# Feed-forward's last rows added in the next block, first attention unit prepared sooner, gate logits by column groups, and fourteen products of ones at the start

### What does this kernel compute?

```python
x = x + _L0_xattn_ref(_layernorm(x), ctx, ...)     # per sequence, softmax, layer norm over all, relu
x = x + _L0_ffn_ref(_layernorm(x), ...)            # fp8: gelu(x Wg) * (x Wu), then Wl
x = x + _L1_xattn_ref(_layernorm(x), ctx, ctx, gamma)
# _L1_ffn_ref on the layer-normed rows:
scores = xf @ gate_w.T + gate_b + bias             # 8 logits for each row: the gate logits
top_scores, top_idx = top_k(scores, 2)
gates = softmax(top_scores)
h = silu(einsum('td,ehd->teh', xf, w1) + b1)
y = einsum('teh,edh->ted', h, w2) + b2             # each row's two experts, weighted by its gates
```

### Which lines change?

Four things. (1) Fourteen bf16 products of ones with 512 columns are issued on TensorE ahead of the first batch; nothing reads them. (2) The last tile of the feed-forward is left in PSUM bank `SM`, which now lives through both blocks; the next block's ScalarE copies it to `carried` and GpSimd adds it to `X` there. (3) The maxima of unit 0 are made earlier in the last group, in two pairs of PSUM banks by turns, and the keys and queries of unit 1 are split in the feed-forward block. (4) For units 3 to 15 the gate logits are made as four fp32 products, each with 32 weight columns (the gate weights, padded with zeros) and 128 moving columns, into four groups of 32 partitions; ScalarE copies that, and one more fp32 product with 8 columns, in a turn of its own on the banks `B`, sums the four. The last three logits are made as before. The core of the diff:

```diff
+WARM = 14
...
-    def __init__(self, nc, st, D):
+    def __init__(self, nc, st, D, SM):
         def ps(name, shape):
             return st.enter_context(nc.psum_tensor("ps_" + name, shape, F32))
 
         self.R = [ps(f"r{k}", [P, D]) for k in range(2)]
         self.A = ps("a", [P, 2, D])
-        self.ST = [ps(f"st{k}", [P, D]) for k in range(2)]
-        self.PV, self.SM = ps("pv", [P, D]), ps("sm", [P, D])
+        self.S = ps("st", [P, 2, D])
+        self.ST = [self.S[:, k, :] for k in range(2)]
+        self.PV, self.SM = ps("pv", [P, D]), SM
 
 
...
+            pe.wait_ge(ones_ok, 1)
+            wide_ones = ones_b[:, None, :].to_broadcast([P, TC, P])
+            for k in range(WARM):
+                pe.matmul(ST[k % 2][:, :], ones_b[:, :], wide_ones, start=True, stop=True)
...
-            pe.wait_ge(ones_ok, 3)
...
-        MAXIMA_AT, ROWS_AT = (2, 16, 22, 29, 35, 42, 48, 55), 62
+        MAXIMA_AT, ROWS_AT = (1, 6, 11, 16, 21, 26, 31, 36), 46
+        pairs = [banks.A, banks.S]
...
-                wait(pe, F.max_ok, k)
+                if k == 1:
+                    pe.wait_ge(gate_ok, NG * HC)
+                wait(pe, F.max_ok, k - 1)
                 for n in range(2):
                     of_head = slice(F.DH * (2 * half + n), F.DH * (2 * half + n) + F.DH)
-                    mm = pe.matmul(TPF[:, n, :], F.parts[of_head, 2, j * P:(j + 1) * P], F.parts[of_head, 0, :], start=True, stop=True)
+                    mm = pe.matmul(pairs[k % 2][:, n, :], F.parts[of_head, 2, j * P:(j + 1) * P], F.parts[of_head, 0, :], start=True, stop=True)
...
-                    if not more and r == G - 1:
+                    if not more and r == 2:
+                        F.high_keys(act, F.parts1, 1)
                         act.wait_ge(F.rows_ps, 1)
                         act.activation(F.mrow[:, :], TPF[0:F.HU * F.TC, 0, 0:P], ACT.Copy).then_inc(F.mrow_ok, 1)
+                    if not more and r == G - 1:
+                        F.high_queries(act, F.parts1, 1)
+                        break
...
-                        dve.tensor_reduce(F.negm[:, 2 * (k % 2):2 * (k % 2) + 2, k // 2], TPF[:, :, :], AX.X, ALU.max, negate=True)\
+                        dve.tensor_reduce(F.negm[:, 2 * (k % 2):2 * (k % 2) + 2, k // 2], pairs[k % 2][:, :, :], AX.X, ALU.max, negate=True)\
                             .then_inc(F.max_ok, 1)
-                        if k == 1:
-                            F.queries(dve, X, 1)
+                    F.queries(dve, X, 1)
...
+                    if not more and r == 2:
+                        F.low_keys(pool, F.parts1, 1)
+                    if not more and r == G - 1:
+                        F.low_queries(pool, F.parts1, 1)
+                        break
...
+    PARTS, GROUP, SUMMED_AT = 256, P // FC, 14
...
+            if s == SUMMED_AT and u >= 3:
+                turn["logits", u - 3] = len(turn)
...
-    for j in range(NU):
+    for j in range(NU - 3, NU):
...
-        gw, gb = sb("gw", [P, FC, E]), sb("gb", [P, 2, E])
+        gw, gb = sb("gw", [P, FC, GROUP]), sb("gb", [P, 2, E])
+        parts_sum, of_expert = sb("parts_sum", [P, P]), sb("of_expert", [P, E])
...
+        carried = sr[:, 0:D // 2].bitcast(BF16)
...
-                    mm = pe.matmul(B[t % 2][:, LOGITS:LOGITS + E], xt[:, f, :], gw[:, f, :], start=f == 0, stop=f == FC - 1)
+                    mm = pe.matmul(B[t % 2][:, LOGITS:LOGITS + E], xt[:, f, :], gw[:, f, 0:E], start=f == 0, stop=f == FC - 1)
                 return mm
+
+            def logit_parts(j, t):
+                pe.wait_ge(b_ok, done("turned", j))
+                for f in range(FC):
+                    of_chunk = slice(GROUP * f, GROUP * f + GROUP)
+                    mm = pe.matmul(B[t % 2][of_chunk, PARTS:PARTS + P], gw[:, f, :], xt[:, f, :], start=True, stop=True)
+                return mm
+
+            def summed_logits(j):
+                t = turn["logits", j]
+                if j == 0:
+                    pe.wait_ge(start_ok, 3)
+                pe.wait_ge(b_ok, t - 1)
+                pe.matmul(B[t % 2][:, LOGITS:LOGITS + E], parts_sum[:, :], of_expert[:, :], start=True, stop=True).then_inc(b_ps, 1)
...
-                    mm = logits(u - 3, t)
+                    mm = logit_parts(u - 3, t) if u < NU else logits(u - 3, t)
...
+                    pe.wait_ge(carried_ok, 1)
...
+                    if 2 * i + 2 == SUMMED_AT and u >= 3:
+                        summed_logits(u - 3)
...
+            def scores_out(j, t):
+                return act.activation(score[:, j, :], B[t % 2][:, LOGITS:LOGITS + E], ACT.Copy)
+
+            def summed_out(j):
+                t = turn["logits", j]
+                act.wait_ge(b_ps, t + 1)
+                scores_out(j, t).then_inc(b_ok, 1)
+
...
-                if 0 <= u - 3 < NU:
-                    ins = act.activation(score[:, u - 3, :], B[t % 2][:, LOGITS:LOGITS + E], ACT.Copy)
+                if 0 <= u - 3 < NU - 3:
+                    ins = act.activation(parts_sum[:, :], B[t % 2][:, PARTS:PARTS + P], ACT.Copy)
+                if NU - 3 <= u - 3 < NU:
+                    ins = scores_out(u - 3, t)
...
-                    act.wait_ge(b_ps, done("logits", j - 1))
+                    act.wait_ge(b_ps, done("mix", j + 2))
...
-            F.high_keys(act, parts[1], 1)
-            F.high_queries(act, parts[1], 1)
+            act.activation(carried[:, :], SM[:, :], ACT.Copy).then_inc(carried_ok, 1)
...
+                    if 2 * i + 2 == SUMMED_AT and u >= 3:
+                        summed_out(u - 3)
...
+                    dve.tensor_reduce(of_expert[:, :], ident_f[:, :].rearrange("p (f e) -> p e f", f=FC)[:, 0:E, :], AX.X, ALU.add).then_inc(start_ok, 1)
...
+                if u + 3 == NU - 1:
+                    dve.wait_ge(x_ok, 1)
...
-            keys(1)
-            queries(1)
...
+            pool.wait_ge(carried_ok, 1)
+            pool.tensor_tensor(X[:, NU - 1, :], X[:, NU - 1, :], carried[:, :], ALU.add).then_inc(x_ok, 1)
...
+            pool.memset(gw[:, :, E:GROUP], 0.0).then_inc(const_ok, 1)
```

More of the change, by code:

```diff
@@ L147, in latent_attention @@
         x_ok = [sem(f"x{k}") for k in range(3)]
+        mrow_zero = sem("mrow_zero")
         theta_in, out_in, norm_in, ones_ok, wo_in = (sem(n) for n in ("theta_in", "out_in", "norm_in", "ones_ok", "wo_in"))
@@ L391, in _ @@
             act.wait_ge(out_in, 64)
-            act.wait_ge(ones_ok, 3)
+            act.wait_ge(mrow_zero, 1)
             def step(i, par, half, now, back, back2, more):
@@ L618, in _ @@
             constants(pool)
-            pool.memset(mrow[:, :], 0.0).then_inc(ones_ok, 2)
+            pool.memset(mrow[:, :], 0.0).then_inc(mrow_zero, 1)
             def row_rstd(i):
@@ L1032, in __init__ @@
         self.a_ps, self.max_ok, self.rows_ps, self.mrow_ok = (sem(n) for n in ("aps", "max", "rows", "mrow"))
+        self.carried_ok, self.x_ok = sem("carried"), sem("x")
     def load_keys(self, sp, ctx_in, u):
@@ L1251, in __init__, with head_attention @@
         self.width = D + 16
-def head_attention(nc, spent, F, T, X, R, ident_f, ones_f, neg_half, ctx_in, ctxt_in, gamma_in, b1, gate_w, gate_b, gate_bias, slots_x, cleared, out, out_rows, copied, EW, ident_b, D, DH, E, TILES):
+def head_attention(nc, spent, F, T, SM, X, R, ident_f, ones_f, neg_half, ctx_in, ctxt_in, gamma_in, b1, gate_w, gate_b, gate_bias, slots_x, cleared, out, out_rows, copied, EW, ident_b, D, DH, E, TILES):
     HU = P // DH
@@ L1355, in head_attention @@
         B = [ps(f"b{k}", [P, D]) for k in range(2)]
-        PV, SM = ps("pv", [P, D]), ps("sm", [P, D])
+        PV = ps("pv", [P, D])
         spare = mine[:, :, :, :].rearrange("p a b e -> p (a b e)")
@@ L1396, in head_attention @@
         ready_ok = sem("ready")
+        carried_ok, x_ok = F.carried_ok, F.x_ok
         sent = [sem(f"sent{k}") for k in range(KEPT)]
         block = st.enter_context(nc.Block(no_gpsimd_drain=True))
+        carried = sr[:, 0:D // 2].bitcast(BF16)
         def weights_at(u, c, h):
@@ L1433, in _ @@
             F.load_keys(sp, ctx_in, 3)
-            sp.dma_start(gw[:, :, :], gate_w.rearrange("(c p) e -> p c e", p=P)).then_inc(w_in, 16)
+            sp.dma_start(gw[:, :, 0:E], gate_w.rearrange("(c p) e -> p c e", p=P)).then_inc(w_in, 16)
             sp.dma_start(gb[:, 0, :], gate_b.to_broadcast([P, E])).then_inc(w_in, 16)
@@ L1564, in _ @@
                     pe.wait_ge(w_in, 48)
-                    pe.wait_ge(const_ok, 7 + KEPT)
+                    pe.wait_ge(const_ok, 8 + KEPT)
                 for i in range(CYCLES):
@@ L1989, in _ @@
                 if u == 3:
-                    dve.wait_ge(const_ok, 7 + KEPT)
+                    dve.wait_ge(const_ok, 8 + KEPT)
+                    dve.tensor_reduce(of_expert[:, :], ident_f[:, :].rearrange("p (f e) -> p e f", f=FC)[:, 0:E, :], AX.X, ALU.add).then_inc(start_ok, 1)
                     dve.wait_ge(w_in, 48)
@@ L1993, in _ @@
```

(9 more changed lines are left out.)

### Where does the old version spend its time?

How to read it: one execution, slowest core, us unless ns; L and a number is a source line. 1 busy time by engine, 2 the same in 40 slices (tenths; PEclk the granted TensorE clock), 3 DMA queues, 4 the chain that set the end, 5 groups by cost and what they waited for, 6 DMA issues and landing times.

```text
span 757.7 us, 14381 instructions
## 1 busy us (share of the span) xinstructions
PE 716.9 (95%) x4257; PEld 302.8 (40%) x4285; DVE 571.8 (75%) x1108; ACT 410.4 (54%) x764; POOL 364.5 (48%) x356
## 2 busy tenths in 40 slices
PE   4999999999999999899999999999998898999995
PEld 2444544444444444212222223222224555555553
DVE  4689999796876868588888898899857666555553
ACT  2555454663646556258777776777776433222221
POOL 4676555113011041355765558776675664433433
PEclk9999999999999999989999999999999999999998
DMA  8999980017264498134343344453565799998985
GB/s 304 386 142 218 293 330 0 1 39 273 100 236 176 152 311 291 46 102 107 89 118 100 98 107 113 136 158 83 171 210 115 165 184 143 133 133 128 134 113 70
DMA packets 114182, 117.51 MB, mean 155 GB/s; under 512 B 54840, under 2 KB 78264, under 8 KB 113856
## 3 DMA queue, kind: packets, MB, share of 16 engines
q1 hardware_dynamic: 103008, 94.48, 43.1%
q0 software_dynamic: 10384, 22.02, 18.0%
q10 hardware_dynamic: 720, 0.13, 0.1%
HBM read 43.61 MB, written 59.56 MB: 136 GB/s over the span
## 4 chain that ended last, share of the span: by engine, by line
PE 29%; DMA 13%; issue 8%; DVE 3%; POOL 2%; POOLq 1%; ACT 1%; DVEq 0%; ACTq 0%
PE l_b L1538 9%; PE l_sm L1557 7%; PE l_pv L1549 7%; DMA out<-t_room,t_tag 6%; DMA out<-l_pvs,t_tag 4%; PE l_a L1479 3%; DMA out<-l_sums,t_tag 2%; DVE l_negm L1771 2%; PE l_b L1492 2%; PE l_b L1529 1%; DMA out<-l_r,t_tag 1%; POOLq L1230 1%; PE l_b L1486 1%; ACT t_room L1679 1%; POOL slots_x L2127 0%
## 5 line engine op out<-in xcount | busy, mean ns | idle before, releaser
L1679 ACT ACTIVATE t_room<-l_b 128x512 f32<-128x512 f32 x256 | 139.0, 595 | 35.9 <-PE l_b L1538 33.7
L1771 DVE TENSOR_REDUCE l_negm<-l_a 128x2 f32<-128x1024 f32 x64 | 75.1, 1219 | 9.4 <-PE l_a L1479 9.2
L1157 PE MATMUL l_a<-w1h,h_stack 128*128 x312 | 76.7, 314 | 3.1 <-DVE l_stack L1210 1.7
L1186 ACT ACTIVATE l_stack<-l_stack 128x352 f32<-128x352 f32 x39 | 19.4, 497 | 105.7 <-DVE l_stack L1210 104.8
L1771 DVE TENSOR_REDUCE h_negm<-l_a 128x2 f32<-128x1024 f32 x56 | 65.9, 1220 | 9.7 <-PE l_a L1479 9.6
L1549 PE MATMUL l_pv<-t_room,l_vt 128*32 128x512 f32 x512 | 69.1, 612 | 0.1
L1557 PE MATMUL l_sm<-t_room,ones_f 128*32 128x512 f32 x512 | 68.2, 604 | 0.0
L852 PE MATMUL ps_r<-f_xt,wg 128*128 128x512 fp8e4 x256 | 65.7, 379 | 0.0
L852 PE MATMUL ps_st<-f_xt,wg 128*128 128x512 fp8e4 x256 | 65.7, 379 | 0.0
L1001 POOL TENSOR_TENSOR X<-X,f_y 128x512 f32<-128x512 f32 x16 | 20.6, 1284 | 79.3 <-ACT f_y L902 79.3
L1240 POOL DMA_INDIRECT out<-t_room,t_tag x20 | 31.7, 1586 | 47.1 <-DVE t_room L1225 34.8
(11 more groups left out here) (302 smaller groups left out, 1560.4 us busy)
## 6 DMA issues: line engine op xcount, KB each, us to landing
slots_x<-empty SPq DMA_DIRECT2D x8, 2376.0 KB, 11.0
slots_x<-empty SPq DMA_DIRECT2D x7, 2112.0 KB, 16.6
h_stack<-h_wide SPq DMA_DIRECT2D x96, 64.0 KB
l_stack<-h_wide SPq DMA_DIRECT2D x96, 64.0 KB
f_stage<-in_w SPq DMA_DIRECT2D x8, 704.0 KB, 7.2
f_stage<-in_w SPq DMA_DIRECT2D x8, 512.0 KB
h_wide<-in_ctx SPq DMA_DIRECT2D x16, 256.0 KB
l_vt<-in_ctx_t SPq DMA_DIRECT2D x16, 256.0 KB, 3.1
```

The source lines that it names most:

```text
L1157: mm = pe.matmul(self.HP[i % 2][:, 0:self.H], T.xt[i % T.AHEAD][:, xp * self.FC + f, :], self.w1[wp][:, bass.ds(e, 1), f * self.H:(f + 1) ...
L1679: act.activation(weights_at(u, c, h)[:, :], B[t % 2][:, :], ACT.Exp, scale=SCALE).then_inc(b_ok, 1)
L1771: dve.tensor_reduce(negm[u % 2][:, 2 * half:2 * half + 2, j], A[half][:, :, :], AX.X, ALU.max, negate=True)\
```

### What were the times without the change?

| | |
|---|---|
| time, median of 3 | 758.33 us (755.49 to 758.91) |
| profiled execution: its own time | 759.41 us |
| profiled execution: span | 757.7 us |
| TensorE busy | 716.9 us (95%) |
| VectorE busy | 571.8 us (75%) |
| ScalarE busy | 410.4 us (54%) |
| GpSimd busy | 364.5 us (48%) |
| mean granted TensorE clock | 0.991 |

### Faster or slower?

The edit hardly moved the run time (-0.33%).

The changed kernel takes 756.08 us (median of 20; before 758.43 us, 20 runs): ratio 0.9967, 95% interval 0.9952 to 0.9981. It is 2.4 us faster, where 8.5 us were forecast, and 756.08 us lies above the range of 746 to 754.5 us. One of the changed kernel's 20 executions took 958.68 us at a mean granted clock of 0.706 and is left out of the ratio; the median of the other 19 is 756.04 us. In a later set of 12 executions beside 17 of the kernel before, the ratio was 0.9978 (0.9961 to 0.9995).

A forecast was written before the change was run, and what follows sets the result against it. The prediction took TensorE to bound the kernel nearly everywhere. Savings of 1.9 us at the start, 3.5 us between the blocks and 3.1 us in units 3 to 15 took 758.3 us to 749.8 us, range 746 to 754.5.

The forecast's parts named there:

- The products of ones at the start: Start of the kernel: the first batch's four fp32 instructions run at full speed from the beginning, saving 1.9 us.
- The step between the blocks: Between the blocks: unit 1's maxima start about 2.7 us sooner and the hole between their runs shrinks 0.8 us; 3.5 us together.
- The column groups: Gate logits of units 3 to 15: less TensorE time even with the summing product and stall, 0.24 us a unit, 3.1 us.
- The sum, 8.5 us at the end: Whole kernel: savings of 1.9, 3.5 and 3.1 us add up to 8.5 us off 758.3 us, giving 749.8 us.
- The strongest way to slower: Units 3 to 15: the summing turn stalls TensorE 1 us in each of 13 units, giving 761.5 us; chance of slower 0.03.

### Why the prediction missed: three true savings, summed to the end past a hand-over that VectorE bounds

**Main cause.** The change does make TensorE reach the experts 5.5 us sooner (568.91 against 574.44 us), but by the fourth expert tile only 0.8 us of that is left in the profiled run. Two things take it: waiting for VectorE's chain (1.9 us, all that the column-group logits had won) and, in that trace, 10.2 us of low clock behind the waits (2.8 us more).

1. The hand-over from the attention units to the experts waits for VectorE and GpSimd. A serial chain (small table instructions, the result of unit 14, its addition to `X`, its statistics and normalising) sets when TensorE may go on. The column-group logits, which make TensorE faster, do not move that chain. Counted from a point in unit 2, ahead of the first of them, VectorE is at unit 14's result after 212.3 to 213.2 us in five traces with them and after 212.4 to 213.2 us in four with the old logits, while TensorE is at the first expert tile after 211.9 to 212.9 us and 214.0 to 214.8 us. So TensorE waits 1.30 us for the normalised rows, and 1.00 us for the first expert tile's hidden rows. From the first tile to the fourth it takes 15.9 to 16.0 us in four of the five, and 13.9 to 14.2 us in the four with the old logits: the gain is waited away. Eleven products of ones put into the waits do not change that (15.88 us in both traces).
2. After those waits the granted clock fell to 0.50 (the 1.2 of the 1.2 and 2.4 GHz levels), for 10.2 us in one trace of the changed kernel and 3.4 us in another; the fourth tile began at 587.59 us in the one and 584.21 us in the other, 3.4 us apart, of which 0.6 us were there at the first tile. The 2.8 us left are the cost of the long low clock; the short one costs nothing by the fourth tile (15.88 us from the first, as with the products and a full clock). With the eleven products the clock stayed at 1.00 there in both traces, and on one chip the time was 1.9 us lower by the ratios and 1.2 us by the medians (0.9953 against 0.9978, intervals just overlapping). The two traces of that chip do not show this gain, for the kernel without the products had only the short low clock in its own. The timed executions do: of the changed kernel's 31, 18 had a mean granted clock under 0.992 and were slower than the others by 3.3 us in the median in each of the two sets, while with the products 1 of 12 had. Where in them the clock was low is not on record. The profiled execution, 758.01 us with the lowest mean clock (0.987), is one of the slow 18. The Trainium skill, page "TensorE: Matmul & The Clock Gate", section "HAM oscillation — how this bites in real kernels", tells of a kernel whose waits between groups of products let the clock drop again. The traces agree with that in kind, with 0.50 granted behind waits of 1.30 and 1.00 us.

**Point by point.**

- *The products of ones at the start win 1.9 us.* On the four fp32 instructions right (3.75 to 1.95 us), at the second batch 1.3 us, for TensorE then waits 1.23 us for ScalarE. The feed-forward ends at 317.14 us without them and at 315.2 to 316.3 us with them, so they still count there; against the kernel before, which ends it at 316.35 us, the profiled kernel is only 0.8 us ahead, since TensorE waits 0.97 us for the first maxima, which the change moved forward. At the end nothing measurable: without these products the ratio is 0.9965, with them 0.9967 and 0.9978, with intervals of 1 to 1.6 us to either side.
- *The step between the blocks wins 3.5 us.* Right: 3.4 us in the trace (with the 0.8 us won before it taken off, unit 1's maxima start 2.8 us sooner, and the hole between their two runs shrinks by 0.5 us, where 0.8 were forecast). From the feed-forward's end to the transposes in unit 2 it is 44.1 us before and 40.6 to 41.8 us in the ten traces that have this step, 2.3 to 3.5 us less. The kernels that keep this step and the products at the start but have the old logits are at 0.9943 and 0.9959 (4.3 and 3.1 us faster than before), and the one without the products at the start is at 0.9965. The step between the blocks is the part that all of them share, so the measured gain is put down to it; it was not run alone.
- *The column groups win 0.24 us in each of 13 units, 3.1 us.* In units 3 to 6 the gain was larger, 0.34 us a unit (15.69 to 15.35 us): eight products in column groups of 128 columns held TensorE for 0.22 us, not the estimated 0.4. From unit 7 on, where VectorE has the routing as well, it stops: TensorE waits more, 3.2 us in sum between 436 and 566 us where it was 1.4. At the first expert tile 1.9 us of the 3.1 were there, in the mean of the nine traces, by the fourth tile none, and at the end none that can be measured: in three pairs that differ in the logits alone, old against new, the ratios were 0.9959 against 0.9978 (same chip), 0.9982 against 0.9989, and 0.9939 against 0.9930 with the products at the hand-over. No pair's difference is clear of its intervals. Whether the column groups cost up to 1.4 us without the products stays open.
- *The sum, 8.5 us at the end.* This is the step that failed. Three savings on TensorE were added and carried to the end unchanged, because TensorE was busy nearly everywhere; what is left is 2.4 us. The column groups' part of it came to nothing at the fourth expert tile, as TensorE waits there for a chain of VectorE and GpSimd that they do not move, and the waits brought a low clock that the sum has no term for. Yet in the slices from 568 to 606 us the page before shows TensorE at 8 tenths, not 9, and the forecast never asked what would be waited for there if TensorE came 5 us sooner.
- *The strongest way to slower.* A stall of 1 us behind the summing turn did not occur; after the sum the next score comes at once, with 0.04 us of issue.

**What a try to remove the wait showed.** With eleven of VectorE's table instructions moved behind the second expert tile's bias, TensorE no longer waited for the normalised rows and began the third tile at 575.42 us and not 577.99; but it then waited 3.01 us for VectorE's part of the second tile, its clock fell to 0.50 again, and the kernel took 757.35 us (ratio 0.9989). So that this one run alone was at fault is not borne out: moved to that place, it made the next part of VectorE's work late. Other places were not tried.

### What carries over to other kernels?

Before savings on one engine are summed to the end, go to each place where the kind of work changes and ask which engine's chain is ready last there, and whether it moves with the saving; a saving on TensorE ends at the first such place whose chain it does not shorten. Look also at what the new waits do to the clock: here waits of 1.30 and 1.00 us cost 2.8 us more in half-rate products behind them in one trace, and nothing more in another. Work that costs nothing to fill such a wait can be worth more than a faster product ahead of it: 1.2 to 1.9 us here, where the faster logits won nothing that could be measured.

### What did the runs show of the hardware that was not expected?

- The low clock is not the same from run to run. The changed kernel's two traces have 13.7 and 3.4 us of it (the stretch at the very end left out), 10.2 and 3.4 us of that at the hand-over, with nearly the same waits there. The kernel before has 6.8 us between the blocks and 3.4 us near 603 us.
- A VectorE instruction of 128x8 elements took 2.81 us, where its neighbour of the same form took 0.17 us. It ran from 561.66 to 564.47 us, and two GpSimd instructions ran back to back from 561.93 to 564.43 us. In the kernel before the like instruction took 0.23 us with no GpSimd arithmetic beside it:

```profile
561.45 0.17 DVE L2000 TENSOR_SCALAR l_mine<-l_mine 128x8 f32<-128x8 f32 x1
561.66 2.81 DVE L2001 TENSOR_SCALAR l_mine<-l_start 128x8 f32<-128x8 f32 x1
561.93 1.28 POOL L2160 TENSOR_TENSOR l_sr<-l_sums,l_r 128x512 f32<-128x512 f32 x1
563.15 1.28 POOL L2162 TENSOR_TENSOR l_pvs<-l_pvs,l_r 128x512 f32<-128x512 f32 x1
```

  So it is throughout: 2.81 to 2.83 us in all six traces with column groups, 0.17 to 0.23 us in all five with the old logits. It lies in the chain that bounds the hand-over. Where VectorE's list has its old order, it takes 12.9 to 13.0 us from unit 13's statistics to unit 14's result with column groups and 11.95 to 11.97 us with the old logits. So this meeting of the two engines may account for 0.95 of the 1.9 us waited away; no run here moves it.

  The Trainium skill, page "SBUF — State Buffer", section "🔬 SBUF: two separate sides", says that some VectorE instructions share a port pair with GpSimd as an exclusive lock, held for a whole instruction. The end of the 2.81 us, 0.04 us behind the second GpSimd instruction, agrees with that; no run here separates the two engines to prove it.
- Eight fp32 instructions in four column groups with 128 columns held TensorE for 0.22 us; with 512 columns they hold it for 0.99 us, so a quarter of the columns held it for about a quarter of the time.
